# Four mixture-of-experts stages rewritten: smaller row units, rows fetched by a table

**Profiler page.** The page is one execution under the profiler, slowest core; times in us unless marked ns, Lnnn a source line. Parts: engine busy times, 40 slices in busy tenths (PEclk is TensorE's granted clock), DMA queues, the critical chain, the costliest instruction groups (busy, mean ns, idle before and its releaser), DMA issues. The chain is left out here.

```text
span 2816.3 us, 38883 instructions
## 1 busy us (share of the span) xinstructions
PE 2384.3 (85%) x13600; PEld 1851.4 (66%) x13600; DVE 1041.1 (37%) x2407; ACT 723.3 (26%) x1600; POOL 574.3 (20%) x690
## 2 busy tenths in 40 slices
PE   5999899994889999993897379999958998997773
PEld 3565788883778888882554268898845654555552
DVE  5554423334441111115554312222245544554243
ACT  1444211111222222220445111111113442552000
POOL 5310311221022011114210410000023113112342
PEclk9999799997879999996899589999978998997897
DMA  6853345556035555546574212113036526751465
GB/s 143 181 83 58 131 165 191 197 198 180 30 126 193 187 194 194 191 143 120 95 120 102 107 41 102 67 66 112 23 83 74 69 28 100 110 92 54 133 181 156
DMA packets 182851, 339.41 MB, mean 121 GB/s; under 512 B 20864, under 2 KB 155689, under 8 KB 172098
## 3 DMA queue, kind: packets, MB, share of 16 engines
q1 hardware_dynamic: 167618, 304.50, 42.1%
q0 software_dynamic: 15104, 33.19, 3.2%
HBM read 222.67 MB, written 71.62 MB: 104 GB/s over the span
## 5 line engine op out<-in xcount | busy, mean ns | idle before, releaser
L1479 PE MATMUL L2f_pU<-L2f_tileT,L2f_weights 128*128 128x256 f32 (+1 forms) x1536 | 283.8, 346 | 0.8 <-DVE L2f_tileT L1657 0.8
L1479 PEld LDWEIGHTS L2f_pU<-L2f_tileT,L2f_weights 128*128 128x128 f32 x1536 | 254.4, 192 | 28.0 <-DVE L2f_tileT L1657 1.2
L1492 PE MATMUL L1f_pY<-L1f_weights,L1f_hidden 128*128 128x256 f32 x1024 | 226.3, 380 | 0.0
L1492 PEld LDWEIGHTS L1f_pY<-L1f_weights,L1f_hidden 128*128 128x128 f32 x1024 | 193.1, 190 | 24.8
L1790 ACT ACTIVATE L1f_hidden<-L1f_pU,L1f_weights 128x256 f32<-128x256 f32 x256 | 107.3, 470 | 347.4 <-PE L1f_pU L1479 347.4
L1784 ACT ACTIVATE L2f_gate<-L2f_pU 128x256 f32<-128x256 f32 (+1 forms) x192 | 66.8, 348 | 414.9 <-PE L2f_pU L1479 414.9
L1479 PE MATMUL L1f_pU<-L1f_tileT,L1f_weights 128*128 128x256 f32 x768 | 169.7, 380 | 0.0
L1479 PEld LDWEIGHTS L1f_pU<-L1f_tileT,L1f_weights 128*128 128x128 f32 x768 | 146.2, 190 | 19.5
L1670 DVE TENSOR_TENSOR L2f_hidden<-L2f_gate,L2f_pU 128x256 f32<-128x256 f32 (+1 forms) x192 | 72.4, 377 | 204.4 <-ACT L2f_gate L1784 204.2
L1492 PE MATMUL L2f_pY<-L2f_weights,L2f_hidden 128*128 128x256 f32 x640 | 142.1, 380 | 0.0
L1492 PEld LDWEIGHTS L2f_pY<-L2f_weights,L2f_hidden 128*128 128x128 f32 x640 | 120.0, 190 | 15.0
(11 more groups left out here) (622 smaller groups left out, 4406.3 us busy)
## 6 DMA issues: line engine op xcount, KB each, us to landing
L1f_weights<-in_L1f_w SPq DMA_DIRECT2D x32, 2052.0 KB, 8.3
L0f_weights<-in_L0f_w SPq DMA_DIRECT2D x40, 1152.0 KB
L2f_weights<-in_L2f_w SPq DMA_DIRECT2D x8, 3072.0 KB, 10.3
L3f_weights<-in_L3f_w SPq DMA_DIRECT2D x40, 384.0 KB, 3.2
L0f_xs<-pad SPq DMA_DIRECT2D x16, 387.0 KB, 9.3
L0f_x_tile<-L0f_xs SPq DMA_DIRECT2D x24, 258.0 KB, 4.7
L1f_xs<-pad SPq DMA_DIRECT2D x1, 6192.0 KB, 25.5
L1f_x_tile<-L1f_xs SPq DMA_DIRECT2D x24, 258.0 KB, 7.5
```

The costliest lines, as they stand in the source:

```text
L1479: last = nc.tensor.matmul(bank[:, half, 0:nt * P], wt[wpar][:, at:at + P], src, start=(c == 0), stop=(c == KC - 1))
L1492: last = nc.tensor.matmul(pY[par][:, t, :], hid[par][:, blk, t * P:(t + 1) * P], wt[wpar][:, f.up + blk * D:f.up + (blk + 1) * D], start=( ...
```

**Starting point.**

| what | value |
|---|---|
| median of 3 runs | 2812.54 us (2808.93 to 2824.76) |
| the profiled execution's own time | 2818.02 us |
| its span in the trace | 2816.3 us |
| mean granted clock of TensorE | 0.915 of full speed |
| PE busy | 2384.3 us (85%) |
| PEld (weight load) busy | 1851.4 us (66%) |
| DVE, ACT, POOL busy | 1041.1, 723.3, 574.3 us |
| moved by DMA | 339.41 MB, mean 121 GB/s |

**Reference program.**

```python
x = x + attention(layernorm(x), ctx)          # four kinds, L0 to L3
x = x + ffn(layernorm(x))                     # four kinds, L0 to L3
# ffn of L0 (hidden 352); L3 the same with hidden 128 or less, L1 with gelu and biases and hidden 1024
logits = xf @ gate_w.T
topw, topi = top_k(softmax(logits), 2);  topw = topw / topw.sum(-1)
eo = silu(xf @ wg[e]) * (xf @ wu[e]) @ wd[e]  # for the rows whose choice is e
y = sum over both choices of topw * eo
shared = silu(xf @ swg) * (xf @ swu) @ swd    # all rows
return y + shared
# ffn of L2 (hidden 1024): rank of a row within its expert; rows of rank >= 640 are dropped
```

**Modification.** The list of sorted rows in DRAM is gone, and with it the filling of it, the scatter and the weights and destinations behind the rows. The normalised rows are stored to DRAM as they are. A table (which token sits in which slot) is built by matmuls of one-hot matrices, and GpSimd gathers each unit's rows from DRAM by it. The list has at most 9 units of 256 rows and 21 of 128 (L2 as before). All loops over units are written out. The down projection of a unit is issued after the up projection of the next. Shared units are put between the steps of the routing, and in L0 and L1 a few of them behind the routed ones; a shared expert's weights are loaded once per run of its units. Weight buffers: 3, 3, 2, 6 for L0 to L3 (2 each before). Outputs are scattered unweighted, and the weights are applied while the two choices are added to x. Attention weights come in two buffers, a stage ahead; the output is stored in four parts.

```diff
+NF, NH = 9, 21
+HOT = 8
+YB, XS = 3, 8
...
+FFNS = [Ffn("L0f", 3, True, 2, ACT.Silu, 3, router_steps=(2, 4, 6, 8), gaps=(1, 1, 1), tail=4,
+            combine_at=((), (0,), (1, 2), (3,))),
+        Ffn("L1f", 8, False, 1, ACT.Gelu_apprx_tanh, 3, router_steps=(4, 8), gaps=(1, 1, 1), tail=2,
+            combine_at=((), (0, 1, 2, 3))),
+        Ffn("L2f", 8, True, 0, ACT.Silu, 2),
+        Ffn("L3f", 1, True, 2, ACT.Silu, 6, x_blocks=12, router_steps=(2, 3, 4, 5, 6, 7, 8), gaps=(2, 1, 2))]
...
+def schedule(f):
+    shared = [Unit(("shared", n), 2, tile=i) for n in range(f.shared) for i in range(XT)]
...
+        for i in range(NF):
+            routed += [full[i]] + half[2 * i:2 * i + 2]
+        routed += half[2 * NF:]
+    head = len(shared) - f.tail
+    units = shared[:head] + routed + shared[head:]
...
         @block.sync
+            def load_weights(n):
+                (kind, e), choice, _ = loads[n]
+                to = n % WB
+                if n >= WB:
+                    last = units[loads[n - WB][2]]
+                    if L1:
+                        wait_taken(sp, last)
+                    else:
+                        sp.wait_ge(y_ready, last.i + 1)
...
         @block.gpsimd
-            for c in range(TK):
-                for t in range(NT):
-                    gp.indirect_dma_start(xs[:, :], bass.IndirectOffsetOnAxis(ap=pos[:, c, t:t + 1], axis=0),
-                                          rows[:, c, t, :], None, bounds_check=last_slot,
-                                          oob_is_err=False).then_inc(dispatched, 16)
...
+            def gather(u):
+                if u.x_free:
+                    gp.wait_ge(tT_ready, u.x_free)
+                for n in range(u.nt):
+                    gp.indirect_dma_start(xin[:, u.x_at + n, :], None, xd[:, :],
+                                          bass.IndirectOffsetOnAxis(ap=src[:, u.col + n:u.col + n + 1], axis=0),
+                                          bounds_check=last_token, oob_is_err=False).then_inc(x_loaded[u.x_sem], 16)
...
+            gp.wait_ge(table_read, 2)
+            for u in routed:
+                send(u)
+                if u.r + ahead < len(routed):
+                    gather(routed[u.r + ahead])
...
         @block.tensor
+            def step(u):
+                up(u)
+                if u.i + 1 < len(units) and units[u.i + 1].routed:
+                    transpose_rows(units[u.i + 1])
+                if u.i:
+                    down(units[u.i - 1])
...
+            def table():
+                for i in range(HOTS):
+                    pe.wait_ge(hot_ready, i + 1)
+                    pe.wait_ge(value_ready, i + 1)
+                    for n in range(HOT):
+                        last = nc.tensor.matmul(pTab, hot[i % 2][:, n, :], values[i % 2][:, n, :],
+                                                start=(i == 0 and n == 0), stop=(i == HOTS - 1 and n == HOT - 1),
+                                                skip_group_check=True)
+                    last.then_inc(hot_used, 1)
...
+            for work, gap in ((counts, before_counts), (ranks, before_ranks), (table, before_table)):
+                for u in units[n:n + gap]:
+                    step(u)
+                n += gap
+                work()
...
         @block.vector
+            def combine(q, last_shared):
+                v.wait_ge(back_loaded[q], 16 * TK)
+                if last_shared:
+                    v.wait_ge(y_added, last_shared)
+                for c in range(TK):
+                    for t in range(4 * q, 4 * q + 4):
+                        nc.vector.scalar_tensor_tensor(out=k.x[:, t, :], in0=back[:, c, t, :], scalar=wts[:, c, t:t + 1],
+                                                       in1=k.x[:, t, :], op0=ALU.mult, op1=ALU.add).then_inc(combined, 1)
...
         @block.scalar
+            def rows_out(u):
+                act.wait_ge(y_ready, u.i + 1)
+                if u.y_free:
+                    act.wait_ge(y_sent[u.y_at], u.y_free)
+                nc.scalar.copy(yy[u.y_at][:, 0:u.nt, :], pY[u.i % 2][:, 0:u.nt, :]).then_inc(y_out, 1)
```

More of the change, by code:

```diff
@@ L71, in __init__ @@
         self.groups = blocks if gated else blocks // 2
-        self.banks = {4: 4, 3: 3, 8: 4, 1: 2}[self.groups]
-        self.tiles = shared * XT + RT
+        self.w_bufs, self.x_blocks = w_bufs, x_blocks
+        self.router_steps, self.gaps, self.tail, self.combine_at = router_steps, gaps, tail, combine_at
         self.capacity = None
-FFNS = [Ffn("L0f", 3, True, 2, ACT.Silu), Ffn("L1f", 8, False, 1, ACT.Gelu_apprx_tanh),
-        Ffn("L2f", 8, True, 0, ACT.Silu), Ffn("L3f", 1, True, 2, ACT.Silu)]
+FFNS = [Ffn("L0f", 3, True, 2, ACT.Silu, 3, router_steps=(2, 4, 6, 8), gaps=(1, 1, 1), tail=4,
[4 more added lines that the diff above has]
+        Ffn("L3f", 1, True, 2, ACT.Silu, 6, x_blocks=12, router_steps=(2, 3, 4, 5, 6, 7, 8), gaps=(2, 1, 2))]
 CAP = -(-(-(-T * TK * 5 // 4)) // E)
 FFNS[2].capacity = CAP
[L81 to L94, removed]
 def clear_semaphores(nc):
@@ L1230, in _, with __init__, feed_forward @@
             batch(B - 1, 1, True)
-def feed_forward(nc, k, dram, f):
-    L1, L2, L3 = f.name == "L1f", f.name == "L2f", f.name == "L3f"
+class Unit:
+    def __init__(self, key, nt, tile=None, col=None, choice=None):
+        self.key, self.nt, self.tile, self.col, self.choice = key, nt, tile, col, choice
+        self.routed = col is not None
+def schedule(f):
+    shared = [Unit(("shared", n), 2, tile=i) for n in range(f.shared) for i in range(XT)]
+    if f.capacity:
+        routed = [Unit(("expert", e), nt, col=CAP // P * e + at) for e in range(E) for at, nt in ((0, 2), (2, 2), (4, 1))]
+    else:
+        full = [Unit(("full", i), 2, col=2 * i, choice=i) for i in range(NF)]
+        half = [Unit(("half", i), 1, col=2 * NF + i, choice=NF + i) for i in range(NH)]
+        routed = []
+        for i in range(NF):
[3 more added lines that the diff above has]
+    units = shared[:head] + routed + shared[head:]
+    loads = []
+    n_r = n_s = at = 0
+    sent, came = [0] * YB, [0] * XS
+    block_user, tT_user = {}, {}
+    for i, u in enumerate(units):
+        u.i = i
+        if not loads or loads[-1][0] != u.key:
+            loads.append([u.key, u.choice, i])
+        loads[-1][2] = i
+        u.load = len(loads) - 1
+        if not u.routed:
+            u.s, n_s = n_s, n_s + 1
+            continue
+        u.r, n_r = n_r, n_r + 1
+        if at + u.nt > f.x_blocks:
+            at = 0
+        u.x_at, at = at, (at + u.nt) % f.x_blocks
+        u.x_free = max([block_user.get(u.x_at + n, 0) for n in range(u.nt)] + [u.r - XS + 1])
+        for n in range(u.nt):
+            block_user[u.x_at + n] = u.r + 1
+        u.x_sem = u.r % XS
+        came[u.x_sem] += u.nt
+        u.x_need = 16 * came[u.x_sem]
+        u.y_at = u.r % YB
+        u.y_free = 16 * sent[u.y_at]
+        sent[u.y_at] += u.nt
+    return units, routed, loads, [16 * n for n in sent]
+def feed_forward(nc, k, dram, f, attn_next=None):
+    L0, L1, L2, L3 = [f.name == n for n in ("L0f", "L1f", "L2f", "L3f")]
     st = Stage(nc, f.name)
@@ L1245, in feed_forward @@
     second_norm = sem("second_norm")
[L1246 to L1249, removed]
+    w_loaded = [sem(f"weights{i}_loaded") for i in range(f.w_bufs)]
+    b2_loaded = [sem(f"b2_{i}_loaded") for i in range(f.w_bufs)] if L1 else None
@@ L1254, in feed_forward @@
+    y_sent, back_loaded = [sem(f"y{i}_sent") for i in range(YB)], [sem(f"back{i}_loaded") for i in range(4)]
+    combined, out_stored, attn_loaded = sem("combined"), sem("out_stored"), sem("attn_loaded")
+    units, routed, loads, all_sent = schedule(f)
+    G, NB, WB = f.groups, 4, f.w_bufs
+    NC = E * CAP // P if L2 else 2 * NF + NH
+    H_PER_GROUP = 1 if f.gated else 2
     mv = st.sb("mv", [P, 4, NT])
-    rows = st.sb("rows", [P, TK, NT, XW])
+    back = st.sb("back", [P, TK, NT, D])
+    xn = back[:, 0, :, :]
@@ L1267, in feed_forward @@
     tot = st.sb("totals", [P, P])
[L1268 to L1277, removed]
+    r16 = [st.sb(f"row{i}", [P, NT]) for i in range(3)]
@@ new lines, in feed_forward @@
+    wts = st.sb("choice_weight", [P, TK, NT])
+    count, fulls, halves, taken, rest = [st.sb(f"seg{i}", [P, E]) for i in range(5)]
+    ones8, scan = st.sb("ones8", [P, E]), st.sb("scan", [P, E])
+    span = st.sb("full_span", [P, 2, E])
+    base = [st.sb(f"base{i}", [P, E]) for i in range(3)]
+    cmp = st.sb("compare", [P, E, 2 * E])
+    cmpt = st.sb("tile_compare", [P, NF + NH, E])
+    tef, te = st.sb("tile_expert_f", [P, NF + NH]), st.sb("tile_expert", [P, NF + NH], I32)
+    slot = st.sb("slot", [P, TK, NT])
@@ L1285, in feed_forward @@
-    pU = [st.pb(f"pU{i}", [P, 2, ST]) for i in range(f.banks)]
+    yy = [st.sb(f"y{i}", [P, 2, D]) for i in range(YB)]
+    pU = [st.pb(f"pU{i}", [P, 2, ST]) for i in range(NB)]
     pX = st.pb("pX", [P, KC, ST])
@@ L1288, in feed_forward, with hot_at, wait_taken, wait_hidden @@
```

(118 more changed lines are left out.)

846 lines of the change are left out of this document (365 added, 481 removed).

**Outcome.** Change in run time: -4.8%.

The changed kernel took 2680.6 us (median of 4 runs, 2676.96 to 2690.91), the kernel before 2815.97 us beside it: a ratio of 0.9524, 95% interval 0.9484 to 0.9563. That is faster, by 135 us where 220 were forecast, and 0.6 us above the range. The profiled span fell from 2816.3 to 2675.3 us, by 141 us.

The account below looks back on a forecast made before the run. TensorE was taken to limit L1f's and L2f's routed tiles; elsewhere hiding its idle time pays. Savings 52 + 75 + 30 + 70 = 227 us, less 5 to 10 for combining, about 220, gave 2595 us, range 2520 to 2680.

Parts of the forecast that it names:

- Starts and ends: L0f and L1f: shared units now cover routing and return, about 37 us in each, 75 us saved together.
- Combining with weights: Adding the two choices with their weights takes longer on VectorE, by some 5 to 10 us.
- Fewer rows: Routed tiles of L1f and L0f: smaller units save 60 and 32 us, 52 net after 40 given back.
- The 40 given back: L0f and L1f: each half needs a whole weight load; two in a row outrun it with three buffers, costing 40 us.
- L2f, 30 us forecast: L2f's 50.4 us wait for first rows goes, one-hots, table and first gather cost perhaps 20: 30 us saved, matmuls stay.
- the 20 us of the forecast: L2f: one-hots, table and first gather, replacing the wait for first rows, cost perhaps 20 us.
- L3f, 70 us forecast: L3f: 37 us saved in routed tiles by GpSimd's issue pace, about 33 by shared units.
- the 37: L3f's routed tiles, 113 us: GpSimd issues 39 gathers and 39 sends at 0.97 us, 76 us, so 37 saved.
- the other 33: L3f: shared units without reloads, behind the routing, save about 33 us.
- The strongest way to the slower side: Weight loads land in 12.5 us beside gathers and sends; with 2 us L3f transfers and a slow table, 2835 us.

**Why the prediction was right and wrong.**

What made the kernel faster is two parts of the change: routed units of 128 rows beside those of 256, and shared units spread over the routing and the end of a stage. With all routed units at 256 rows the kernel takes 2753.3 us, with the shared units not spread 2763.5, with both undone 2829.58: 0.33% (interval 0.22 to 0.45) above the kernel before, against 2680.6 with both. (In the two kernels with all units at 256 rows some 17 us lie in the attention stages, which were not edited, and no run shows why; in the feed-forward stages alone the kernel with both undone is 3.1 us longer than before.) All other parts of the change together gain 21.7 and 20.4 us in L2f and L3f and cost 20.2 and 25.0 in L0f and L1f. Of these parts only the table was measured by itself; what the dropped scatter and fills gain alone is not shown.

The direction was right, the size was not: 135 us of the 220 came. The step that failed is the term "Starts and ends", 75 us for L0f and L1f, of which 27 came. It set the shared units against the idle time of the old routing and of the ends, and put the new routing's own time in these two stages at nothing; what replaced the old routing there cost 45 us. The other terms fell short by 18 us in L3f, 12 in the rows and 11 in L2f.

- **Starts and ends, 75 us forecast, 27 came: the failed term.** The forecast read 3.8 us of work in 20 us of L0f's end and took some 37 us in each stage as covered by shared units. So much idle time there was: TensorE idled 82 us in the routing, the shared tiles and the ends of L0f and L1f together. The cover works too: with the shared units taken out of the routing and the ends, L0f and L1f take 75.1 us longer than in the changed kernel, and 72.2 where all units have 256 rows. That this meets the 75 is in part luck, since it is the cover of a longer routing.

  That longer routing is what was left out. With no shared unit in it, it takes 54.2 us in L0f and 53.8 in L1f, against 29.6 before in each, and TensorE works 36 us in it instead of 21, at the lower clock level. The largest new piece is the table: 64 matmul records from 360.2 to 374.0 us, 13.8 us in L0f, and 11 in L1f; issued twice, it costs 64 us more in the whole kernel. Where nothing covers it, TensorE also waits 11 us for the table's first values. The forecast priced it in L2f alone.

  With units of 256 rows and no spread, L0f and L1f are 45.2 us longer than before. So 72.2 less 45.2 leaves 27.0, and the traces before and after agree: of the 82 us of idle time 37 stay, and TensorE's work in these stretches grows by 18. The largest rest is L1f's end: VectorE starts to add the routed outputs only 5 us before the last matmul ends, and TensorE idles for 19.7 of the stage's last 42.0 us.
- **Combining with weights, 5 to 10 us longer forecast: not seen.** From the last matmul of L0f and of L1f to the next stage's first normalising it takes 32.2 and 34.8 us before, and 32.0 and 34.4 with both main parts undone.
- **Fewer rows, 92 us less 40 given back to the stream of weights, 52 net: right in its mechanism, 40 came.** With shared work taken out, L0f's routed units fell from 198.2 to 187.5 us and L1f's from 342.6 to 313.6, 39.7 us in sum; with all units back at 256 rows the two stages are 10.6 and 29.2 us longer, which is the same. The 40 given back are 44 in the trace: TensorE waits 19.3 and 25.0 us ahead of up projections there. The reason was right as well. A buffer comes free when its unit's output is done, so a load has one up and one down projection of time; where both are those of small units that is about 7 us in L1f, and a load takes 8.7. With a fourth weight buffer in both stages (and one output buffer of L1f moved to make room) the kernel takes 2624.33 us, 56.3 less, and those waits vanish. So this cost was not the price of small units but of one buffer.
- **L2f, 30 us forecast: 18.6 came.** The wait of 50.4 us for the first rows went, but its replacement cost more than the 20 us of the forecast: table 13.4 us, and waits of 5.7 us for the values and 5.7 for the first gather; the wait for the normalised rows grew by 3.3. From start to first matmul of a routed unit L2f went from 92.1 to 70.3 us. Its matmuls stayed, as forecast (426.5 and 428.7 us).
- **L3f, 70 us forecast: 52 came.** That GpSimd's indirect transfers set the pace is what the trace shows, but their price was mis-sized: 0.97 us is the busy time of one, the step from one to the next is 1.3 us, since 0.3 us pass between two. In 95.3 us of routed units GpSimd issued 70 of the 78; before they took 122.2 us. So 26.9 of the 37 us came there, and 25.2 of the other 33. With 96 transfers instead of 78, and units of 256 rows, L3f grows by 21.5 us. Here are three of them after (start, length, engine, instruction, idle before):

```profile
2589.35 1.02 POOL L1419 DMA_INDIRECT L3f_x_rows<-normalised,L3f_source  x1 [0.30 <-issue]
2590.68 1.01 POOL L1426 DMA_INDIRECT choices_out<-L3f_y,L3f_destination  x1 [0.30 <-issue]
2591.99 1.02 POOL L1419 DMA_INDIRECT L3f_x_rows<-normalised,L3f_source  x1 [0.31 <-issue]
```

The Trainium skill's page "Perfetto Trace Analysis", section "DMA Instruction — SWDGE (GPSIMD)", says that such a record ends when the descriptors are made, not when the data has moved. The trace agrees: the records take 1.02 us, and the gathers of L3f land 3.8 us after their issue.

- **The strongest way to the slower side** was a load that lands in 12.5 us. It did not come: 8.7 us in L1f, 5.5 in L0f. But its mechanism, loads that come late, is what the fourth buffer took away.

The Trainium skill's page "Trainium Kernel Development and Optimization", section "Best Practices", tells to double-buffer so that transfers overlap compute. Three buffers here were still short by 56 us, since a load had only one up and one down projection of small units to land in.

**What to carry to other kernels.**

Idle time that a plan means to cover is a gain only after the work has been priced that the same change puts into those stretches, in every stage and on the engine that limits them: here the cover was worth 72 to 75 us, and the new routing under it cost 45. When units get smaller and each needs a whole load, count the time from the moment a buffer is freed to its next use over the smallest neighbours, and compare that with how long a load takes to land; one further buffer was worth 56 us here. Price an engine that issues transfers by the step from one issue to the next, not by the busy time of one.

**What the runs showed of the hardware that was not expected.**

In the run with the table issued twice TensorE's records fill all of 27.5 us in L0f, and still the granted clock is 0.50, the lower level of 1.2 GHz, throughout; loads of weights take 333 ns there and 190 in the feed-forward matmuls at full clock. Ahead of it, from 349 to 357 us, the clock was 1.00, and then TensorE idled 3.1 us for the table's first values. In L1f of the same run no pause lies ahead: the table follows up and down projections at 1.00 without one, starts at 1.00 at 862.2 us, and runs at 0.51 from 868 to 884, with TensorE's records filling all of the time. So the trace's full busy share is no sign that the clock is up. The rows are L0f's table, then in L1f the projections ahead of the table, its first 2 us and its later part:

```profile
core 0: us, PE busy (x) PEld busy (x) DVE busy (x) ACT busy (x) POOL busy (x), PEclk, DMA share, GB/s
360.00:387.50 27.50, 27.50 (x129) 27.50 (x130) 6.25 (x10) 0.38 (x1) 4.86 (x3) 0.50 0.00 1
...
855.00:862.20 7.20, 7.20 (x35) 6.34 (x34) 6.13 (x14) 0.84 (x2) 3.24 (x2) 1.00 0.94 308
862.20:864.20 2.00, 2.00 (x20) 1.98 (x18) 1.38 (x2) 0.00 (x0) 0.00 (x0) 1.00 0.96 353
...
868.00:884.00 16.00, 16.00 (x79) 16.00 (x78) 1.65 (x3) 0.00 (x0) 1.72 (x2) 0.51 0.02 6
```
